# A depthwise convolution split between VectorE and TensorE goes to TensorE whole, with its rows rearranged by on-chip transfers

**Trace summary.** One profiled execution on the slowest core, in us unless ns is written; L12 is line 12 of the kernel. 1 busy time (PEld: TensorE's weight loads), 2 busy tenths in 40 slices (PEclk: granted clock), 3 DMA queues, 4 the chain that ended last, 5 costly groups with the idle time before them and its releaser, 6 DMA issues. The chain is left out here.

```text
span 9818.3 us, 86456 instructions
## 1 busy us (share of the span) xinstructions
PE 8169.7 (83%) x29824; PEld 4507.2 (46%) x29824; DVE 7940.7 (81%) x11557; ACT 4170.7 (42%) x7947; POOL 2330.0 (24%) x717
## 2 busy tenths in 40 slices
PE   4888888888888888888888888888888888888886
PEld 2444444444444444444444444444444444444443
DVE  6888888888888888888888888888888888888883
ACT  1344444444444444444444444444444444444443
POOL 3222222222222222222222212222222222122220
PEclk8898898888888988888888889888888898898886
DMA  0000000000000000000000000000000000000000
GB/s 29 4 3 5 5 2 5 2 5 5 2 5 5 2 5 4 4 5 2 5 5 2 5 5 2 5 2 5 5 2 5 5 2 5 5 2 5 2 4 4
DMA packets 19748, 45.15 MB, mean 5 GB/s; under 512 B 5329, under 2 KB 6883, under 8 KB 19388
## 3 DMA queue, kind: packets, MB, share of 16 engines
q1 hardware_dynamic: 19714, 44.73, 1.5%
HBM read 25.45 MB, written 19.27 MB: 5 GB/s over the span
## 5 line engine op out<-in xcount | busy, mean ns | idle before, releaser
L898 DVE SCALAR_TENSOR_TENSOR acc<-h,kern,acc 128x784 f32<-128x784 f32 x4608 | 4600.2, 1061 | 0.0
L316 PE MATMUL PA<-h1g,wmat 128*128 128x392 f32 x5760 | 2260.9, 527 | 37.7 <-POOL wmat L1179 33.0
L316 PEld LDWEIGHTS PA<-h1g,wmat 128*128 128x128 f32 x5760 | 1141.3, 203 | 810.0 <-issue 343.4
L1187 POOL TENSOR_TENSOR xq<-cen,rn 96x784 fp8e5<-96x784 f32 x128 | 613.4, 4792 | 3596.2 <-ACT rn L718 3596.2
L1179 POOL TENSOR_TENSOR wmat<-c_diag,kerg 128x1920 f32<-128x1920 f32 x192 | 711.8, 3721 | 1321.5 <-DVE kerg L955 1210.7
L1200 POOL TENSOR_TENSOR v<-enh,x 96x784 f32<-96x784 f32 x64 | 540.8, 8450 | 1425.9 <-DVE enh L1083 1425.9
L504 PE MATMUL PC<-v 96*112 96x308 f32 (+2 forms) x896 | 395.5, 547 | 241.4 <-DVE v L1035 210.0
L303 PE MATMUL PD<-xq,w1q 96*128 96x392 fp8e5 x768 | 259.8, 431 | 340.1 <-POOL xq L1187 206.5
L723 ACT ACTIVATE room<-PD 128x784 f16<-128x784 f32 x384 | 312.2, 813 | 524.1 <-PE PD L303 524.1
L966 DVE SCALAR_TENSOR_TENSOR kern<-c_dw,rw,kern 128x75 f32<-128x75 f32 x192 | 447.7, 2332 | 6.8
L710 ACT ACTIVATE sq<-PD 96x784 f32<-96x784 f32 x192 | 157.3, 819 | 693.4 <-PE PD L303 693.4
(11 more groups left out here) (220 smaller groups left out, 14296.0 us busy)
## 6 DMA issues: line engine op xcount, KB each, us to landing
xcur<-in_x SPq DMA_DIRECT2D x64, 294.0 KB, 3.2
out_dram<-xw SPq DMA_DIRECT2D x64, 294.0 KB, 2.6
c_dft<-in_dft SPq DMA_DIRECT2D x1, 1215.8 KB
c_idft<-in_idft SPq DMA_DIRECT2D x1, 1215.8 KB
c_pw<-in_pw SPq DMA_DIRECT2D x1, 1152.0 KB
big<-in_q_w SPq DMA_DIRECT2D x4, 144.0 KB
big<-in_bnw SPq DMA_DIRECT2D x1, 291.0 KB
c_exp_w<-in_exp_w SPq DMA_DIRECT2D x1, 216.0 KB
```

The source lines that it names most:

```text
L316: ins = pe.matmul(PA[:, g % 2, 0:HALF], wmat[:, g % 2, m].rearrange("p s c -> p (s c)"), h1g[:, g, blk:blk + PAIRS, dx:dx + W], start=(m = ...
L898: m = dve.scalar_tensor_tensor(dst, src, k, dst, ALU.mult, ALU.add)
L1187: gp.tensor_tensor(to, cen[:], rn2[:], ALU.mult, **how).then_inc(ready[tag + "_normed"], 1)
```

**Old kernel.**

| | before |
|---|---|
| median time of 3 runs | 9814.46 us (9812.59 to 9816.8) |
| profiled execution, span | 9818.3 us |
| PE busy | 8169.7 us, 83% |
| DVE busy | 7940.7 us, 81% |
| ACT busy | 4170.7 us, 42% |
| POOL busy | 2330.0 us, 24% |
| all DMA | 45.15 MB, 1.5% of the 16 engines' span |

**Reference program.**

```python
pool = x.mean(axis=(2, 3))                       # x is (64, 96, 28, 28)
hdn = relu(pool @ r_w1.T + r_b1)
rw = softmax(hdn @ r_w2.T + r_b2)                # 4 experts, one mixture per image
out = silu(bn1(einsum('oc,bchw->bohw', exp_w, x)))   # 576 hidden channels
kern = einsum('be,eckl->bckl', rw, dw_w)         # 5x5 taps, one set per image and channel
out = silu(bn2(depthwise_conv(out, kern)))       # padding 2, stride 1
s = out.mean(axis=(2, 3))
sc = sigmoid(silu(s @ se_w1.T + se_b1) @ se_w2.T + se_b2)
out = out * sc[:, :, None, None]
wpw = einsum('be,eoc->boc', rw, pw_w)
x = x + bn3(einsum('boc,bchw->bohw', wpw, out))
```

**Change tried.** All 576 channels go to TensorE. A group is 16 channels by 8 input rows on the 128 partitions and gives 16 channels by 4 output rows. 36 groups, in 18 pairs; each pair takes 5 shifts (dx), and each shift two matmuls of 128x64 weights by 196 columns, one into partitions 0 to 63 of PSUM and one into 64 to 127. That is 180 matmuls per image. The layout is made by transfers from one part of SBUF to another: 40 per image bring the expanded rows into place, 16 the mixed taps, and 18 take the results back to channels on partitions. All are issued by the one SP queue, the taps' ahead of the rows'. The taps of VectorE are gone; its mixing of taps moves forward, ahead of the last steps of c. GpSimd builds 36 smaller matrices (128x320) instead of 3 of 128x1920. The expansion of the next image now goes through two PSUM tensors and is spread over the last steps of c; the third and fourth block's activations wait until the first's and second's rows have been moved. Some buffers are shared to make room.

```diff
-NG = 3
-ND = (HID - 64 * NG) // 128
+NB = 5
+GC, ROUT, RIN = 16, 4, 8
+QROWS = H // ROUT
+PAIRS = HID // (2 * GC)
+NQUAD = PAIRS // 2
+CW = QROWS * W
+CONV_STEPS = PAIRS * K5
+WSLOTS = 3
+ASLOTS = 2
...
@@ SP queue
+                    if a:
+                        for q in range(NQUAD):
+                            sp.wait_ge(ready["conv_kept"], q + 1)
+                            for k in (0, 1):
+                                n, j = divmod(2 * q + k, 4)
+                                sp.dma_start(accC[32 * j:32 * j + 32, n, :], accR[:, q % ASLOTS, k * CW:(k + 1) * CW])\
+                                  .then_inc(ready[f"acc_moved{q}"], 16)
+                    if nxt:
+                        sp.wait_ge(ready["kern"], EXPERTS)
+                        if a:
+                            sp.wait_ge(ready["matrices"], PAIRS - WSLOTS)
+                        for s in range(RIN):
+                            f0 = (RIN - 1 - s) * K5
+                            sp.dma_start(kerg[GC * s:GC * s + GC, 0:32, :],
+                                         kernp[:, 0:NB - 1, f0:f0 + ROUT * K5]).then_inc(ready["kerg"], 16)
+                            sp.dma_start(kerg[GC * s:GC * s + GC, 32:2 * PAIRS, :],
+                                         kernp[0:LAST, NB - 1, f0:f0 + ROUT * K5]).then_inc(ready["kerg"], 16)
+                        for n in range(NB):
+                            sp.wait_ge(ready["expanded"], min(2 * n + 2, UNITS))
+                            for s in range(RIN):
+                                sp.dma_start(hR[GC * s:GC * s + GC, 8 * n:min(8 * n + 8, 2 * PAIRS), 0:RUN], group_rows(n, s))\
+                                  .then_inc(ready[f"rows_moved{n}"], 16)
+                        for n in range(NB):
+                            sp.wait_ge(ready[f"rows_moved{n}"], 16 * RIN)
...
@@ TensorE
-                            blk, dx = divmod(m, K5)
-                            ins = pe.matmul(PA[:, g % 2, 0:HALF], wmat[:, g % 2, m].rearrange("p s c -> p (s c)"),
-                                            h1g[:, g, blk:blk + PAIRS, dx:dx + W], start=(m == 0), stop=(m == NMAT - 1))
+                            for t in (0, 1):
+                                data = hR[:, 2 * p + t, dx:dx + QROWS * XW].rearrange("p (y x) -> p y x", x=XW)[:, :, 0:W]
+                                ins = pe.matmul(PA[64 * t:64 * t + 64, q % 2, p % 2 * CW:(p % 2 + 1) * CW],
+                                                wmat[:, p % WSLOTS, t, dx].rearrange("p c r -> p (c r)"), data,
+                                                start=(dx == 0), stop=(dx == K5 - 1))
...
-                    conv(NG * NMAT)
-                    expand(range(0, 2))
+                    expand(range(0, 4))
                     rest(16)
+                    expand(range(4, 6))
                     rest(17)
+                    expand(range(6, 8))
                     rest(18)
+                    expand(range(8, UNITS))
                     rest(19)
-                    expand(range(2, 4))
                     excite()
-                    expand(range(4, 7))
                     project(range(0, 2))
-                    expand(range(7, 2 * ND + NG))
...
@@ ScalarE
+                            n = j // 2
+                            if n in (2, 3):
+                                act.wait_ge(ready[f"rows_moved{n - 2}"], 16 * RIN)
...
@@ VectorE
-                                m = dve.scalar_tensor_tensor(dst, src, k, dst, ALU.mult, ALU.add)
...
-                    taps(3)
+                    route(1)
                     rest(16)
-                    taps(1)
                     rest(17)
-                    taps(1)
                     rest(18)
-                    taps(len(tap_list))
-                    mix_projections()
+                    rest(19)
                     excite()
-                    rest(19)
                     scale_projections()
-                    route(1)
-                    route(2)
```

More of the change, by code:

```diff
@@ L21 @@
 HP, WP = H + 2 * PAD, W + 2 * PAD
-NG = 3
-ND = (HID - 64 * NG) // 128
[L28 to L31, removed]
+NB = 5
+LAST = HID - 128 * (NB - 1)
+GC, ROUT, RIN = 16, 4, 8
[3 more added lines that the diff above has]
+CW = QROWS * W
+XW = W + PAD
+PHASE = (QROWS + 1) * XW
+RUN = QROWS * XW + PAD
+HG = RUN + 2
+EDGE = (QROWS + 2) * XW + PAD
+TAPROWS = 3 + K5 + 3
+CONV_STEPS = PAIRS * K5
+WSLOTS = 3
+ASLOTS = 2
+UNITS = 2 * (NB - 1) + 1
+ACOL = (4 * ROUT * W, 3 * ROUT * W)
 RAD, TOPK = 3, 8
@@ L90, in build @@
         rw = sb("rw", [128, 2, EXPERTS])
[L91 to L100, removed]
+        kernp = sb("kernp", [128, NB, TAPROWS * K5])
+        kerg = sb("kerg", [128, 2 * PAIRS, ROUT * K5])
+        wmat = sb("wmat", [128, WSLOTS, 2, K5, GC, ROUT])
+        wpw = sb("wpw", [128, NB, C])
+        wps = sb("wps", [128, NB, C])
+        h1p = sb("h1p", [128, 2, ROUT * PHASE + PAD])
+        h1x = sb("h1x", [128, 2, EDGE])
+        hR = sb("hR", [128, 2 * PAIRS, HG])
+        accR = sb("accR", [128, ASLOTS, 2 * CW])
+        accC = sb("accC", [128, NB, T])
+        ssum = sb("ssum", [128, NB])
         z = sb("z", [RED, 1])
-        sg = sb("sg", [128, 2, NS])
+        sg = sb("sg", [128, 2, NB])
         xsh = sb("xsh", [C, T])
@@ L263, in build, with phase_rows, hidden_rows, group_rows @@
         assert len(clear) == len(sems)
-        def rows_of(ap, parity):
-            return ap.rearrange("p (y s x) -> p s y x", s=2, x=W)[:, parity]
+        def phase_rows(ap, pr):
+            return ap.rearrange("p (a b x) -> p b a x", b=ROUT, x=W)[:, 2 * pr:2 * pr + 2]
+        def hidden_rows(j):
+            n, pr = j // 2, j % 2
+            if n == NB - 1:
+                return h1x[:, :, XW:XW + QROWS * XW].rearrange("p s (y x) -> p s y x", x=XW)[:, :, :, PAD:PAD + W]
+            at = 2 * PHASE if pr == 0 else XW
+            flat = h1p[:, n % 2, at:at + 2 * PHASE].rearrange("p (s f) -> p s f", s=2)[:, :, 0:QROWS * XW]
+            return flat.rearrange("p s (y x) -> p s y x", x=XW)[:, :, :, PAD:PAD + W]
+        def group_rows(n, s):
+            down = s // ROUT
+            if n == NB - 1:
+                half, part = (1, s % ROUT) if s % ROUT < 2 else (0, s % ROUT - 2)
+                at = (down + (1 - half)) * XW
+                return h1x[LAST * half:LAST * half + LAST, part, at:at + RUN]
+            at = s % ROUT * PHASE + down * XW
+            return h1p[:, n % 2, at:at + RUN]
         def one_pass(i, a, b, c, nxt=True, store=True):
             def expansion_bank(j):
-                return (PC, PA, PD)[j // 2 % 3][:, j % 2, 0:HALF]
+                return (PC, PA)[j // 2 % 2][:, j % 2, 0:HALF]
             with nc.Block(no_gpsimd_drain=True) as block:
@@ L308, in conv @@
                     def conv(count):
[L310 to L314, removed]
-                            blk, dx = divmod(m, K5)
-                            ins = pe.matmul(PA[:, g % 2, 0:HALF], wmat[:, g % 2, m].rearrange("p s c -> p (s c)"),
-                                            h1g[:, g, blk:blk + PAIRS, dx:dx + W], start=(m == 0), stop=(m == NMAT - 1))
-                            if m == NMAT - 1:
+                        for k in range(conv_done[0], min(conv_done[0] + count, CONV_STEPS) if a else 0):
+                            p, dx = divmod(k, K5)
+                            q = p // 2
+                            if dx == 0:
+                                if p >= WSLOTS:
+                                    pe.wait_ge(ready["matrices"], p - WSLOTS + 1)
+                                if q >= 2:
+                                    pe.wait_ge(ready["conv_kept"], q - 1)
+                            for t in (0, 1):
[3 more added lines that the diff above has]
+                                                start=(dx == 0), stop=(dx == K5 - 1))
+                            if dx == K5 - 1:
                                 ins.then_inc(ready["conv_pe"], 1)
@@ L346, in expand @@
                                 if a:
-                                    pe.wait_ge(ready["conv_kept"], NG)
+                                    pe.wait_ge(ready["conv_kept"], NQUAD)
                                 pe.wait_ge(ready["logits_read"], 1)
[L349 to L352, removed]
+                            if j >= 4:
+                                pe.wait_ge(ready["expanded"], j - 3)
                             dst = expansion_bank(j)
-                            if j < 2 * ND:
+                            if j < 2 * (NB - 1):
                                 ins = pe.matmul(dst, cst["exp_w"][:, j // 2 * 128:j // 2 * 128 + 128],
-                                                xcur[:, j % 2 * HALF:(j % 2 + 1) * HALF], start=True, stop=True)
+                                                phase_rows(xcur[:], j % 2), start=True, stop=True)
                             else:
[L358 to L361, removed]
+                                for pr in (0, 1):
```

(80 more changed lines are left out.)

158 lines of the change are left out of this document (58 added, 100 removed).

**Estimate beforehand.** The prediction took TensorE and VectorE, interleaved in a fixed order, to bound the kernel together. Minus 6 and plus 11 made near plus 5 us per pass, 64 times: about 10,100 us, range 9,300 to 11,100.

**Outcome.** Change in run time: +2.0%.

The changed kernel takes 10013.11 us (10006.4 to 10020.69) where the kernel before takes 9815.63 us: 1.020 times as long, 95% interval 1.019 to 1.022, so slower beyond doubt, by about 2%. It is slower by 197.5 us, 3.1 us for each of the 64 passes.

What follows compares the result with a forecast made beforehand.

Steps and rivals of the forecast that it cites:

- Two engines set the pace and VectorE's relief helps the front stretch: Whole pass of 150 us: TensorE works 127 us, VectorE 124; taking 72 us per image of taps from VectorE saves time.
- 8 to 10 us less: Ahead of the last 30 us of a pass: of TensorE's 19 us idle, 8 to 10 come back with VectorE free.
- smaller matmuls: TensorE's new conv: a loss of up to 5 us per pass, set against the 8 to 10 us that come back.
- The conv costs 35 to 40 us per image, not 70: TensorE's conv: twice the columns stream, but matmuls into the two halves of PSUM overlap, so 35 to 40 us.
- The transfers stretch the end from 35 us to 45 to 50: End of a pass: 56 transfers on one queue after the attention hold ScalarE, making 35 us into 45 to 50.
- The issue: Queue at the end of a pass: 0.32 us to issue each transfer, so 18 us for 56.
- The landing of the rows: End of a pass: 1.7 MB that the third and fourth block wait for take some 10 us, behind the taps' 10 to 15.
- what follows ScalarE's release: End of a pass: excitation, projection and output still follow once ScalarE can go on, 20 us.
- The clock stays low in the end: End of a pass: the clock, 0.67 there, stays low while TensorE waits; no time of its own was given.
- Sum: Per pass: minus 6 and plus 11, near plus 5 us, 64 times, giving about 10,100 us.
- The other side: Whole kernel: taps' transfers land within 7 us, TensorE gains its full 12 us, time 9,350 us; faster had chance 0.35.

**Why the change is slower, and where the prediction held.**

The main cause: at the end of every pass 56 on-chip transfers go out on one queue, and the next pass cannot start until they have landed. From the completed attention to the next pass (the end) took 36.9 us before and takes 49.5 us after, 12.6 us more; the stretch ahead of it (the front) fell from 113.3 to 104.1 us, 9.2 us less. The change gives the first four blocks of expanded rows two slots, rooms in SBUF, so that ScalarE must wait until the first two blocks have been moved. With half of the row transfers left out and a slot for each of the four blocks the end took 35.6 us and the kernel 9141.8 us, so that half of the transfers and ScalarE's wait for slots cost 871 us of 10013, more than the 9.2 x 64 = 589 us by which the front became shorter.

Three limits lie nearly on top of each other in that end. An issue takes 0.64 us: with only eight transfers of 5 KB left out the kernel took 9593.6 us, faster than before. The data of the rows take 33.6 us at 116 GB/s: with a slot for every block, and so without ScalarE's 14.6 us of waiting, the kernel still took 9939.6 us, as the last rows landed 12.5 us behind the output. And ScalarE's wait for a free slot: with half of the bytes, 9797.7 us while it stood and 9499.1 us without it. Each edit alone finds the next limit.

The prediction, point by point:

- **Two engines set the pace and VectorE's relief helps the front stretch: right, mis-sized.** It counted on 8 to 10 us less up to 5 for smaller matmuls, minus 6 in its sum; measured minus 9.2. The 8 to 10 came back; the loss by smaller matmuls did not come, as the conv cost 35.1 us and 35.3 before. Putting 75 VectorE instructions of 784 elements, as the taps had, back beside the new conv gave 12092.6 us, nearly all of it in the front. A part of the relief goes by way of GpSimd, which the prediction did not count: TensorE waited 4.7 us per front for GpSimd's results before, and 1.1 after. In the front TensorE is busy for 98.5 of 104.1 us, so little is left to gain there by relief.
- **The conv costs 35 to 40 us per image, not 70: right.** It costs 35.1 us. Near the start of a pass 40 instructions of 196 columns took 3.54 us, where 10 of 392 took 3.58 us before: twice the columns in the same time. The Trainium skill, "TensorEngine Tiling (Array Packing)", section "Tiling Modes", has it that column tiles load and multiply independently of each other; by that the two halves cost what one does, and the trace agrees: 35.1 us for 35,280 columns where 17,640 took 35.3. No run filled one half alone, so that the pairing and not the narrower weights is the reason is argued, not shown.
- **The transfers stretch the end from 35 us to 45 to 50: right; its terms were not.** Measured 49.5. The issue was taken from a load of an image, 0.32 us, so 18 us for 56; on-chip transfers took 0.64 us, 36 us for 56. The landing of the rows was taken as 10 us for the first two blocks behind 10 to 15 for the taps. From the first issue of rows to ScalarE's second release it was 16.6 us; the load that the 10 us were taken from, 294 KB in 3.2 us, would by itself give 18 us for 1.7 MB. The taps took 10.5 us, by issue and not by their 4608 short runs: they landed in 1.9 to 2.5 us each, and with eight of the 16 transfers left out, and 4096 of the runs still there, they took 5.4. That the end came out in its range is in part luck: the rows took 6.6 us more than allowed, the taps hardly more than the least allowed, and what follows ScalarE's release 18.3 us to the output where 20 were allowed. ScalarE resumed 22.0 and 29.2 us behind the attention, where 22 to 28 were forecast. The forecast did not see that the last rows land 1.4 us ahead of the output, a second bound that leaves only 1 us to be won by removing ScalarE's wait (74 us of the kernel, measured).
- **The clock stays low in the end: right, and worth nothing in the comparison.** 0.65 against 0.71 before, with 25.1 us of TensorE work against 28.0. In the 28 us of the row issues TensorE was busy for 9.9 us and the granted clock was 0.50, the lower of its two levels (1.2 of 2.4 GHz). Yet with four slots, at 0.65 too, the output came 33.7 us behind the attention, as in the kernel before at 0.71.
- **Sum: minus 6 in front and plus 11 in the end, plus 5 us per pass, 10,100 us; measured plus 3.1, 10,013 us.** The term that was off most is the front's, minus 9.2 instead of minus 6; the end came out at plus 12.6 for plus 11. The two errors, 3.2 and 1.6 us, have opposite signs and cancel in part.
- **The other side (9,350 us, if the taps' transfers landed within 7 us and TensorE won back a full 12 us per pass):** the taps needed 10.5 us and TensorE's front became 9.2 us shorter. With eight small transfers of 5 KB left out the taps took 5.4 us to issue and the front was 10.3 us shorter than before; the kernel took 9593.6 us. So with the taps out of the way the change is faster, as this side says, but by less than it says.

The Trainium skill, "DMA: Bandwidth & Descriptors", section "Issuing engines are not separate DMA queues", calls the time to initiate a transfer usually small relative to the transfer itself. Here the measurement decides otherwise: 25.4 us of issues beside 33.6 us of data for the 40 row transfers, and with the data halved and ScalarE's wait gone the output was done 4.7 us ahead of the last issue.

Left open: whether two issuing queues would win the 0.64 us per issue back (not tried), how much of the front's 9.2 us is due to the finer pieces of the conv, and how the 135 us front with VectorE's work put back divides between the added work, VectorE and GpSimd slowing each other, the single spare buffer and the lower clock (0.85 for 0.97).

**What to carry to other kernels.**

Moving work from a busy engine to an idle one is worth what the stage with the old bound gives back, less what the rearrangement adds in the stage where it must happen; price the two stages apart, and count transfers as well as bytes, with the issue time of a transfer of the same kind. Transfers that everything behind a barrier waits for should be started as early as their data allow, and in as few pieces as the layout permits. When several limits lie within a few microseconds, one edit alone shows little: removing the wait here gave 74 us, halving the bytes 215 us, and both together 514 us.

**What the runs showed of the hardware.**

- An SBUF-to-SBUF transfer took the SP queue 0.59 to 0.64 us to issue in the median, 0.64 to 0.66 from one to the next, from 5 KB to 106 KB and from 32 runs to 512 alike; a load or store of an image, between SBUF and device memory, took 0.32 to 0.35 us.
- 128 runs of 848 bytes per transfer, each transfer into 16 partitions, back to back, moved 116 GB/s, with the 16 DMA engines shown as full (share 1.1 in the stretch of the rows) and 6.9 us from issue to landing; with half of the runs, landing took 2.4 us. The Trainium skill, "DMA: Bandwidth & Descriptors", section "Anatomy of one DMA — SWDGE (gpsimd) path", gives a fixed cost of about 2 us for transfers that GpSimd issues. The light transfers here, issued by SyncE, landed in 1.9 to 2.5 us, so they come near it.
- GpSimd's and VectorE's elementwise work slowed each other. The same matrix took GpSimd 982 ns, and 1240 when VectorE was filled again; VectorE's added instructions took 1.06 us beside an idle GpSimd and 1.58 beside its matrices. At one place in the kernel before, it was GpSimd alone that gave way:

```profile
5029.54 6.71 DVE L898 SCALAR_TENSOR_TENSOR acc<-h,kern,acc 128x784 f32<-128x784 f32 x7
5029.38 8.56 POOL L1200 TENSOR_TENSOR v<-enh,x 96x784 f32<-96x784 f32 x1 [22.29 <-DVE enh L1083]
```

  The seven taps took 6.71 us, as seven did with GpSimd idle; GpSimd's one instruction took 8.56, which is the 1.84 us that it takes in the changed kernel and the taps' 6.71 together.
